# Embedding and two LayerNorms in rounds of tiles, attention in groups of four

**Trace summary.** One profiled execution on the slowest core, in us unless ns is written; L12 is line 12 of the kernel. 1 busy time (PEld: TensorE's weight loads), 2 busy tenths in 40 slices (PEclk: granted clock), 3 DMA queues, 4 the chain that ended last, 5 costly groups with the idle time before them and its releaser, 6 DMA issues. The chain is left out here.

```text
span 2902.7 us, 38922 instructions
## 1 busy us (share of the span) xinstructions
PE 2451.0 (84%) x16199; PEld 1008.4 (35%) x16199; DVE 871.6 (30%) x1616; ACT 1546.7 (53%) x2151; POOL 96.3 (3%) x111
## 2 busy tenths in 40 slices
PE   4634847477489799999999999999999999999766
PEld 3423746466322323333323323323323323333222
DVE  5486768676635601000100000000000000000264
ACT  3548575854243455555555555555555555555422
POOL 5300000000000000000000000000000000000010
PEclk9766668677679899999999999999999999999978
DMA  4212111111000000000000000000000000000001
GB/s 48 30 40 59 31 30 31 30 31 59 18 0 8 6 1 1 1 1 1 1 1 1 1 1 1 1 1 1 1 1 1 1 1 1 1 1 1 4 0 29
DMA packets 57296, 34.39 MB, mean 12 GB/s; under 512 B 20734, under 2 KB 55270, under 8 KB 56870
## 3 DMA queue, kind: packets, MB, share of 16 engines
q1 hardware_dynamic: 54054, 26.98, 3.4%
q0 software_dynamic: 3072, 4.98, 1.5%
HBM read 27.50 MB, written 4.46 MB: 11 GB/s over the span
## 5 line engine op out<-in xcount | busy, mean ns | idle before, releaser
L1774 ACT ACTIVATE sigmoid_attention_sig<-sigmoid_attention_ps_s 128x1024 f32<-128x1024 f32 x1024 | 992.6, 1021 | 766.0 <-PE sigmoid_attention_ps_s L1724 766.0
L1737 PE MATMUL sigmoid_attention_acc<-sigmoid_attention_sig,sigmoid_attention_v 128*64 128x512 f32 x4096 | 991.6, 605 | 0.0
L1737 PEld LDWEIGHTS sigmoid_attention_acc<-sigmoid_attention_sig,sigmoid_attention_v 128*64 128x64 f32 x4096 | 248.3, 136 | 504.6 <-issue 342.2
L1724 PE MATMUL sigmoid_attention_ps_s<-sigmoid_attention_y_hi,sigmoid_attention_x_hi 64*128 64x512 f16 x2048 | 393.9, 381 | 0.6 <-ACT sigmoid_attention_sig L1774 0.5
L1724 PE MATMUL sigmoid_attention_ps_s<-sigmoid_attention_y_hi,sigmoid_attention_x_lo 64*128 64x512 f16 x2048 | 388.4, 376 | 0.0
L1724 PE MATMUL sigmoid_attention_ps_s<-sigmoid_attention_y_lo,sigmoid_attention_x_hi 64*128 64x512 f16 x2048 | 388.4, 376 | 0.0
L1783 DVE TENSOR_SCALAR sigmoid_attention_y_hi<-sigmoid_attention_ps_p 128x512 f16<-128x512 f32 x64 | 44.3, 692 | 743.6 <-PE sigmoid_attention_ps_p L1699 743.6
L1724 PEld LDWEIGHTS sigmoid_attention_ps_s<-sigmoid_attention_y_hi,sigmoid_attention_x_hi 64*128 64x128 f16 x2048 | 99.0, 93 | 476.3 <-ACT sigmoid_attention_sig L1774 313.1
L1790 DVE TENSOR_SCALAR sigmoid_attention_v<-sigmoid_attention_ps_p 128x512 f32<-128x512 f32 x64 | 43.6, 691 | 523.7 <-PE sigmoid_attention_ps_p L1705 522.9
L1724 PEld LDWEIGHTS sigmoid_attention_ps_s<-sigmoid_attention_y_hi,sigmoid_attention_x_lo 64*128 64x128 f16 x2048 | 99.7, 94 | 121.2
L1052 PE MATMUL state_space_layers_ps_s<-state_space_layers_u,tate_space_layers_turned 128*64 128x64 f32 x1024 | 49.3, 281 | 104.3 <-DVE state_space_layers_u L934 68.7
(11 more groups left out here) (399 smaller groups left out, 2297.0 us busy)
## 6 DMA issues: line engine op xcount, KB each, us to landing
state_space_layers_toep<-kernel_rows SPq DMA_DIRECT2D x32, 512.0 KB, 4.8
parked_resid<-all_resid SPq DMA_DIRECT2D x1, 2048.0 KB, 6.7
state_space_layers_u<-parked_resid SPq DMA_DIRECT2D x1, 2048.0 KB, 7.8
out_h<-end_turned SPq DMA_DIRECT2D x8, 256.0 KB, 3.1
embed_tokens_rows<-in_rows,embed_tokens_index POOLq DMA_INDIRECT x64, 3.5
state_space_layers_w_in<-in_L_attn_Wout SPq DMA_DIRECT2D x8, 32.0 KB, 4.0
tate_space_layers_b_left<-in_L_attn_bout SPq DMA_DIRECT2D x1, 256.0 KB, 4.8
kernel_rows<-state_space_layers_krow SPq DMA_DIRECT2D x16, 7.9 KB, 1.7
```

Source lines behind the costliest of these rows:

```text
L1724: last = nc.tensor.matmul(ps_s[u % 2][:, h, :], xs[rows, t * P:(t + 1) * P], ys[rows, n % 2, :], start=part == 0, stop=part == 2)
L1737: last = nc.tensor.matmul(acc[blk % 2][h * D:(h + 1) * D, :], v[:, b % 2, j, 2 * hp + h, :], sig[:, u % RING, h, :], start=j == 0 and hp = ...
L1774: nc.scalar.activation(sig[:, u % RING, :, :], ps_s[u % 2][:, :, :], ACT.Sigmoid, scale=SCALE / (X_UP * Y_UP)).then_inc(sig_ok, 1)
```

**Old kernel.**

| what | value |
|---|---|
| time before, median of 3 runs (lowest to highest) | 2896.95 us (2895.93 to 2903.39) |
| the profiled execution, its own time | 2904.41 us |
| its span in the trace | 2902.7 us |
| TensorE matmul busy | 2451.0 us (84%) |
| ScalarE busy | 1546.7 us (53%) |
| VectorE busy | 871.6 us (30%) |
| sigmoids of the attention, 1024 | 992.6 us busy, 1021 ns each |
| mix matmul instructions of the attention, 4096 | 991.6 us busy, 605 ns each |

**Reference program.**

```python
item_h = gelu(item_emb @ w_item + b_item)      # rows of three tables, gathered by id
geo_h = gelu(fourier_feat @ w_geo + b_geo)
visit_h = gelu(visit_feat @ w_visit + b_visit)
fused = layer_norm(gelu(cat([item_h, geo_h, visit_h]) @ w_fuse + b_fuse), gamma, beta)
h = item_emb + 0.1 * fused * (item_ids != 0)
# state-space layers; the first of them normalises its input a second time
z = layer_norm(layernorm(h), ln_scale[0], ln_bias[0])
...
# sigmoid attention, 8 heads, on x = layernorm(h)
q, k, v = x @ Wq, x @ Wk, x @ Wv
attn = sigmoid(einsum('bifh,bjfh->bijh', q, k) * 8.0)
h = h + relu(einsum('bijh,bjfh->bifh', attn, v).reshape(b * s, f * h) @ Wo)
```

**Change tried.** In the embedding the ring grows to six groups. The residual is first set to the masked offset of the LayerNorm, and each group's rows are added as they arrive. The embedding's LayerNorm, the LayerNorm behind it and the first normalisation of the state-space layers run inside the embedding stage, in three rounds of 24, 24 and 16 tiles, while later rows are gathered. The second LayerNorm of a tile takes its deviation from the variance of the first, so it has no statistics of its own. Both feature copies move to ScalarE, the item and geo projections become two 64 x 64 matmuls, and the pole parameters are computed in two parts. The state-space stage then begins with the pole factors. In the attention TensorE takes the scores of four units and then the mixes of these four; the score slots in PSUM go from two to three, the accumulator and the projection bank from two to one, and the first 16 value projections use the score banks and are copied by VectorE and ScalarE in turn.

```diff
-    RING = 4
+    RING = 6
     NG = TILES // GROUP
     GT = GROUP * P
+    ROUNDS = ((0, 24), (24, 48), (48, 64))
...
+    fused = y
+    decay = u[:, :, :].rearrange("p d t -> p (d t)").rearrange("p (q k) -> p q k", k=P)
...
+            def project(g):
+                pe.wait_ge(feat_sb, g + 1)
+                nc.tensor.matmul(ps_h[0:D, :], w_ig[0:D, :], featT[0:D, g % 2, :], start=True, stop=True)
+                nc.tensor.matmul(ps_h[D:P, :], w_ig[D:P, :], featT[D:P, g % 2, :], start=True, stop=True)
+                nc.tensor.matmul(ps_hv[:, :], w_v[D:P, :], visitT[D:P, g % 2, :], start=True, stop=True).then_inc(proj, 1)
...
+            poles_scalar(act)
+            act.wait_ge(loaded, 16 * (N_LOADS - 1))
+            act.wait_ge(zeroed, 5)
+            features(0)
+            for g in range(NG):
+                act.wait_ge(proj, g + 1)
+                nc.scalar.activation(hidT[:, g % 2, :], ps_h[:, :], ACT.Gelu, bias=b_ig[:, :])
+                nc.scalar.activation(hidvT[0:D, g % 2, :], ps_hv[:, :], ACT.Gelu, bias=b_v[:, :]).then_inc(hid_ok, 1)
+                if g + 1 < NG:
+                    features(g + 1)
+                act.wait_ge(fuse_mm, g + 1)
+                nc.scalar.activation(fused[:, g * GROUP:(g + 1) * GROUP, :], ps_f[g % 2][:, :, :], ACT.Gelu).then_inc(fuse_ok, 1)
+                if g < pw.QUARTERS:
+                    if g == 0:
                         act.wait_ge(pw.cols_ok, 1)
-                        for i in range(pw.QUARTERS):
-                            pw.turns(act, 0, i)
-                    if g == 4:
-                        pw.trigonometry(act, 0)
-                    if g == 7:
-                        pw.decays(act, 0, decay[:, :, :])
-
-            poles_scalar(act)
-            act.wait_ge(loaded, 16 * N_LOADS)
-            visit(0, 0)
-            for it in range(NG // RING):
-                rounds(it, it == NG // RING - 1)
-            act.wait_ge(root_in, 1)
-            nc.scalar.activation(stat[:, 2], stat[:, 1], ACT.Sqrt).then_inc(root_out, 1)
+                    pw.turns(act, 0, g)
+                if g == 5:
+                    pw.trigonometry(act, 0)
+                    pw.decays(act, 0, decay)
+                if g == 7:
+                    embed_root(0)
+                if g == 9:
+                    row_root(0)
+                if g == 11:
+                    normalise(0, 0, 12)
+                if g == 12:
+                    normalise(0, 12, 12)
+                if g == 14:
+                    embed_root(1)
+            row_root(1)
+            embed_root(2)
+            normalise(1, 24, 24)
+            row_root(2)
+            normalise(2, 48, 16)
...
+            def add_rows(g):
+                r = g % RING
+                tiles = slice(g * GROUP, (g + 1) * GROUP)
+                dve.wait_ge(gathered[r], (g // RING + 1) * 16 * GROUP)
+                nc.vector.tensor_tensor(resid[:, tiles, :], resid[:, tiles, :], rows[:, r * GROUP:(r + 1) * GROUP, 0:D], ALU.add).then_inc(rows_used, 1)
+
+            def statistics(src, first, last):
+                for t in range(first, last):
+                    nc.vector.bn_stats(halves[:, t, :], src[:, t, :])
+
+            def variance(n, at, done):
+
+                t = slice(*ROUNDS[n])
+                even, odd = halves[:, t, 1], halves[:, t, 4]
+                dve.drain()
+                nc.vector.tensor_tensor(stat[:, at, t], even, odd, ALU.add)
+                nc.vector.tensor_tensor(stat[:, at + 1, t], even, odd, ALU.subtract)
+                nc.vector.tensor_tensor(stat[:, at + 2, t], halves[:, t, 2], halves[:, t, 5], ALU.add)
+                dve.drain()
+                nc.vector.scalar_tensor_tensor(stat[:, at + 1, t], stat[:, at + 1, t], 0.25, stat[:, at + 1, t], ALU.mult, ALU.mult)
+                dve.drain()
+                nc.vector.scalar_tensor_tensor(stat[:, at + 3, t], stat[:, at + 2, t], 1.0 / D, stat[:, at + 1, t], ALU.mult, ALU.add).then_inc(done, 1)
+
+            def embedded(n):
+                t = slice(*ROUNDS[n])
+                bc = [P, ROUNDS[n][1] - ROUNDS[n][0], D]
+                dve.wait_ge(embed_sd, n + 1)
+                nc.vector.reciprocal(stat[:, 5, t], stat[:, 4, t])
+                nc.vector.scalar_tensor_tensor(fused[:, t, :], over_last(stat[:, 0, t], D), -0.5, fused[:, t, :], ALU.mult, ALU.add)
+                dve.drain()
+                nc.vector.tensor_tensor(stat[:, 5, t], stat[:, 5, t], keep[:, t], ALU.mult)
+                nc.vector.tensor_tensor(fused[:, t, :], fused[:, t, :], gamma[:, 0, :].unsqueeze(1).broadcast_to(bc), ALU.mult)
+                dve.drain()
+                nc.vector.tensor_tensor(fused[:, t, :], fused[:, t, :], over_last(stat[:, 5, t], D), ALU.mult)
+                dve.drain()
+                nc.vector.tensor_tensor(resid[:, t, :], resid[:, t, :], fused[:, t, :], ALU.add)
+                dve.drain()
+                statistics(resid, *ROUNDS[n])
+                variance(n, 6, row_var)
+            def scales(n):
+                t = slice(*ROUNDS[n])
+                dve.wait_ge(row_sd, n + 1)
+                nc.vector.reciprocal(stat[:, 12, t], stat[:, 10, t])
+                nc.vector.reciprocal(stat[:, 13, t], stat[:, 11, t])
+                dve.drain()
+                nc.vector.scalar_tensor_tensor(stat[:, 14, t], stat[:, 6, t], -0.5, stat[:, 12, t], ALU.mult, ALU.mult).then_inc(scale_ok, 1)
+                nc.vector.tensor_tensor(stat[:, 15, t], stat[:, 10, t], stat[:, 13, t], ALU.mult)
+
+            def affine(n):
+                t = slice(*ROUNDS[n])
+                bc = [P, ROUNDS[n][1] - ROUNDS[n][0], D]
+                dve.wait_ge(hs_ok, n + 1)
+                nc.vector.tensor_tensor(y[:, t, :], hs[:, t, :], over_last(stat[:, 15, t], D), ALU.mult)
+                dve.drain()
+                nc.vector.tensor_tensor(y[:, t, :], y[:, t, :], gamma[:, 1, :].unsqueeze(1).broadcast_to(bc), ALU.mult)
+                dve.drain()
+                nc.vector.tensor_tensor(u[:, :, t].rearrange("p d t -> p t d"), y[:, t, :], beta[:, 1, :].unsqueeze(1).broadcast_to(bc), ALU.add)
...
             LAG = 2
-            for g in range(RING):
-                take(g, g, group(g))
+            for g in range(NG):
+                add_rows(g)
                 if g >= LAG:
-                    norm(g - LAG, group(g - LAG))
-                if g == RING - 1:
+                    dve.wait_ge(fuse_ok, g - LAG + 1)
+                    statistics(fused, (g - LAG) * GROUP, (g - LAG + 1) * GROUP)
+                if g == 1:
+                    other_poles()
+                if g == 4:
                     for i in range(pw.QUARTERS):
                         pw.fractions(dve, 0, i)
                     pw.chunk_turns(dve, 0)
-            for it in range(1, NG // RING):
-                for r in range(RING):
-                    g = it * RING + r
-                    take(g, r, group(g))
-                    norm(g - LAG, group(g - LAG))
-                    if g == NG - RING:
-                        for i in range(pw.QUARTERS):
-                            pw.products(dve, 0, i, decay[:, :, :])
+                if g == 7:
+                    variance(0, 0, embed_var)
+                    for i in range(pw.QUARTERS):
+                        pw.products(dve, 0, i, decay)
+                if g == 8:
+                    embedded(0)
+                if g == 10:
+                    scales(0)
+                if g == 13:
+                    variance(1, 0, embed_var)
+                    affine(0)
+                if g == 15:
+                    embedded(1)
             for g in range(NG - LAG, NG):
-                norm(g, group(g))
-            dve.drain()
-            nc.vector.tensor_scalar(stat[:, 1], stat[:, 1], 1.0 / D, LN_EPS, ALU.mult, ALU.add)
-            dve.drain()
-            dve.nop().then_inc(root_in, 1)
-            dve.wait_ge(root_out, 1)
-            nc.vector.reciprocal(stat[:, 0], stat[:, 2])
-            dve.drain()
-            nc.vector.tensor_tensor(stat[:, 0], stat[:, 0], keep[:, :], ALU.mult)
-            dve.drain()
-            nc.vector.tensor_tensor(fused[:, :, :], fused[:, :, :], over_last(stat[:, 0], D), ALU.mult)
-            dve.drain()
-            nc.vector.tensor_tensor(resid[:, :, :], resid[:, :, :], fused[:, :, :], ALU.add)
-
-
-def state_space_layers(nc, m, A, resid, ident, dram_k, pw):
+                dve.wait_ge(fuse_ok, g + 1)
+                statistics(fused, g * GROUP, (g + 1) * GROUP)
+            variance(2, 0, embed_var)
+            scales(1)
+            embedded(2)
+            scales(2)
+            affine(1)
+            affine(2)
...
-            act.wait_ge(S["params"], N_PARAMS)
-            for n in range(ROUNDS):
-                root(n)
-            for n in range(ROUNDS):
-                for piece in range(RT // PIECE):
-                    normalise(hs, resid, n, piece)
             taps_out(0)
             for h in range(SLOTS):
```

(147 more changed lines are left out.)

336 lines of the change are left out of this document (169 added, 167 removed).

**Estimate beforehand.** TensorE's own order of work was taken to bound the attention. Attention minus 46 us (59 saved, 13 charged) and early stages minus 33 us summed to minus 79 us, or 2818 us, between 2775 and 2860.

**After the run.** Faster: a run takes 3.6% less time than it did.

The changed kernel takes 2796.71 us (median of 4 runs, 2794.95 to 2798.64) where the kernel before takes 2900.17 us (median of 4 runs with it): a ratio of 0.9643, 95% interval 0.9622 to 0.9663, or 103 us less. The profiled execution took 2797.47 us, with a span of 2795.7 us, 107.0 us shorter than before.

What follows compares the result with a forecast made beforehand.

Steps and rivals of the forecast that it cites:

- Changing between scores and mixes costs TensorE time, and groups of four halve the changes: Attention, TensorE: about 0.23 us per change there and back; 512 changes become 256, removing 59 us.
- The fourth score set would lose 0.05 us a group to the first sigmoid, 13 us in all: Attention: the fourth score set needs the first's slot, read at 1.84 us against 1.97; charged 13 us.
- A slower kernel if the sigmoids gate each group: Attention: 0.55 us lost in each of 256 groups (141 us), giving about 2946 us; chance of slower 0.05.
- Both early waits of TensorE, 66 us, go, and half of that comes back at the end of the embedding: Early stages: waits of 30.5 us (pole factors) and 35.5 us (second LayerNorm) go, half returns: minus 33 us.
- the whole second wait: Before layer 0: TensorE waits 35.5 us for the second LayerNorm, and the change takes this wait away.

**Why the prediction was right, and where its sizes were off.**

The kernel fell from 2900.2 to 2796.7 us, by 103 us. The forecast was 2818 us, 79 us less than the median known then, in a range of 2775 to 2860. **The main cause is the attention: with its new version alone the kernel took 2830.0 us, 73 us less than before.** With the old order, two scores and then two mixes, put back in the changed kernel, all new buffers kept, 62 us of it returned. The forecast had given the attention 46 us and the early stages 33.

**Changing between scores and mixes costs TensorE time, and groups of four halve the changes: right.** The forecast read 0.23 us for one change there and back and expected 59 us. In the traces two old cycles without a projection take 2 x 3.27 = 6.54 us and one new cycle 6.28 us (ScalarE's first sigmoid of a group at 1110.43, of the next at 1116.71), so a change there and back costs 0.26 us, and 256 of them make 67 us; the stretch from first to last sigmoid shrank by 65.9 us. The records show where it goes: the step into the mixes is 0.31 us where two scores are 0.22 apart, the first mix step is 0.48 us where the others are 0.43, and the step back into the scores is 0.53 us instead of 0.43 (the weights of the last mix step are loaded at 2007.67, one step of 0.43 us ahead of it, and the next score starts at 2008.63). The 0.31 us also lie between a score and a projection that are both f16 and where TensorE waits for nothing, so neither the type nor a late sigmoid explains it. At such a change the weights are loaded only when the matmul starts, not one step ahead. The Trainium skill, page TensorEngine Tiling (Array Packing), section Key Properties, says that changing the tiling mode, not just the tile, drains TensorE; the trace agrees, with 0.09 us on top of a 0.22 us step at each such change out of the scores.

**The fourth score set would lose 0.05 us a group to the first sigmoid, 13 us in all: this is the term of the sum that was mis-sized.** It measured nothing. The sigmoid of the first set releases the weight load of the fourth at 2003.75 us, and the matmul follows at 2003.77, one ordinary step after the third set's last; no step between scores in the whole attention is longer than 0.23 us. The margin is indeed thin, but it is a margin. Beside it, the forecast left out the first 16 value projections, now read by two engines: 4.1 us from the mixture's last activation to the first sigmoid.

**A slower kernel if the sigmoids gate each group: it did not happen, because of the third slot.** With two slots the kernel took 3031.8 us, 0.91 us more in each group, and there the trace shows score sets that wait for sigmoids.

**Both early waits of TensorE, 66 us, go, and half of that comes back at the end of the embedding: near in size, but by luck.** The forecast let half come back without working it out from a row: 33 us. With the attention changed alone 33 us were left for the early stages (2830.0 to 2796.7 us); the two traces give 35.5 us. But the split is another. One wait of 42.4 us stays. The end of the embedding behind its last gelu grew from 14.3 to 28.9 us, which is the part that the forecast saw; then TensorE waits for the parameters of the next stage, which land 13.4 us after that stage begins, 8 us after the pole factors are ready. The first matmul into the states comes 45.1 us earlier, though the embedding ends 7.0 us later. Inside layer 0 about 15 us are given back: from the first matmul into the states to the third of the layer's four passes on VectorE 56.4 us go by where 41.8 did before. VectorE waits there 5.9 us for a step behind the turns of layer 1 on ScalarE and works 7.6 us on the fractions of layer 1, two steps of working out that layer's poles which had stood ahead of layer 0. Not all that lies between the two traces is the change: from 300 to 340 us, in layer 0, the kernel before ran at a granted clock of 0.50, and at 0.71 when only its attention was changed, with the same code in this stage. Layer 0, from its first matmul into the states to the first transposes of its output, took 77.6 us in the one and 70.3 us in the other, and 85.9 us in the changed kernel.

**What made the early gain is for the most part not the overlap.** With the same LayerNorm work moved behind the last rows the time was 2803.5 us, which the runs cannot tell from the changed kernel's: the loop got 25.6 us shorter and the tail 27.6 us longer. With the second LayerNorm's statistics, root and scaling put back the time rose to 2810.5 us, so dropping that pass is worth 14 us of about 35. The other 20 us are what is left over. The forecast had put the whole second wait, 35.5 us, down to the second LayerNorm; 9.4 us of it were the turns of layer 1, between ScalarE's two scalings, and ScalarE had worked from 196.4 to 256.3 us almost without a break. Now the pole factors and the turned weights no longer stand behind the LayerNorms on VectorE and ScalarE. The larger ring, the copies on ScalarE and the split projections are in the remainder too: it is found by subtraction, and no run isolated any part of it.

**What to carry to other kernels.**

Where matmuls of different tile shapes alternate, read the steps between start times at the seams: if a seam is wider than a step, put more of one shape together, and give the consumer one buffer more so that the longer run has no wait (with two slots for groups of four the same order lost 233 us). Work moved into a loop "while data arrives" is not free if the engines that set the loop's step have to do it: here the loop took 25.6 us more and the tail 27.6 us less. Before counting on an overlap, ask which engine sets the loop's step. And before counting a wait as gone, ask what would end it next: here 13.4 us of loading parameters, which starts only with the stage, came to stand behind the pole factors.

**What the runs showed of the hardware that was not expected.**

The granted clock of a stage can differ between executions of the same code. The kernel before and the kernel with its attention alone changed run the same code in layer 0; their rows from 300 to 340 us follow (length, PE, PEld, DVE, ACT, POOL busy with instructions, granted TensorE clock, DMA share, GB/s), first the kernel before:

```profile
300.00:340.00 40.00, 34.55 (x268) 32.83 (x268) 26.36 (x40) 10.53 (x15) 0.00 (x0) 0.50 0.00 1
```

and the kernel with the new attention alone:

```profile
300.00:340.00 40.00, 34.78 (x437) 32.16 (x438) 28.63 (x55) 17.57 (x35) 0.00 (x0) 0.71 0.01 1
```

The same 32 matmuls of this stage, first in the kernel before and then in the other:

```profile
321.13 7.09 PE L1066 MATMUL state_space_layers_ps_y<-state_space_layers_u,state_space_layers_toep 128*128 128x64 f32 x32
316.40 3.79 PE L1066 MATMUL state_space_layers_ps_y<-state_space_layers_u,state_space_layers_toep 128*128 128x64 f32 x32
```

At 0.50, the level of 1.2 GHz, they took 7.09 us instead of 3.79. Such a stretch moves the early rows of a trace by several us without any change of the program.

The granted clock may also have taken part in the price of the overlap. With the rounds in the loop and with the rounds at the end TensorE stands almost idle from 60 to 90 us (0.30 and 1.64 us busy), and the granted clock of that stretch is 0.59 and 0.56, near 0.50. From 90 to 120 us it is 0.61 with the rounds in the loop (0.73 in two other kernels with the same embedding), and 0.87 with them at the end, mostly at 2.4 GHz. With the rounds at the end the groups of the embedding settle to 4.38 us each (the first gelus of three groups start at 109.90, 114.28 and 118.65 us); with them in the loop even a group without inserted work takes 5.7 us (109.03 to 114.71 us). Between the last gelus of groups 6 and 15 lie 67.2 us with the rounds in the loop (65.2 and 65.3 us in those two others) and 40.3 us without. ScalarE's inserted work, with its table loads of 1.28 us, is about 17 us of the 26.9, and the rest is left to the lower clock and to waits, which no run told apart.
